# Decay scans moved into the experts' stage, query norms taken from transposed queries, and an inverse cut into unequal quarters

## The chip, the cores and the metric

One core of one Trainium2 chip runs the whole kernel. The metric is the device time of one launch in microseconds (us), lower is better. All times below are measured on the chip; the profile is one recorded execution.

## The reference, cut to what matters

The layer takes 4 sequences of 512 tokens with 256 features, normalises them, sends them through a gated delta rule with 16 heads (64 pairs of sequence and head) and through a mixture of experts, and multiplies the two results.

```python
xn = _layernorm(x)
mixed = silu(conv4(xn @ W_qkv)); q, k, v = split(mixed)
q = _l2norm(q) * DK ** (-0.5); k = _l2norm(k)     # x * rsqrt(sum(x*x) + 1e-6)
beta = sigmoid(xn @ W_b); g = -exp(A_log) * softplus(xn @ W_a + dt_bias)
def step(S, inp):                                  # 512 tokens, one after the other
    S = S * exp(g_t); kv_mem = k_t @ S
    delta = (v_t - kv_mem) * b_t
    S = S + outer(k_t, delta); return S, q_t @ S
o = scan(step) * silu(xn @ W_z)
s = (o * rsqrt(mean(o*o) + 1e-6) * norm_weight) @ W_out
g = silu(routed_experts(xn) + shared_expert(xn))   # 8 experts of 176, top 2; shared 352
out = x + s * g
```

The kernel cuts 512 tokens into 4 chunks of 128. Inside a chunk the products of the decays `exp(g)` between any two tokens form a triangular 128 x 128 matrix, and the recurrence becomes the solution of a triangular system, for which the inverse of a 128 x 128 triangular matrix is made from inverses of 32 x 32 blocks.

## The kernel before, in words

The program has two blocks of code, one after the other. Semaphores written by hand order all engines; each engine's instructions run in the order in which they are written.

**The front** (function `front`) normalises the tokens, computes decays and routing weights, and then runs the experts' stage (class `Moe`): 56 rounds (4 sequences x 14 tiles of 128 hidden units) of gate projection, up projection and down projection. Operands are split in a high and a low part on ScalarE (ACT) and GpSimd (POOL). The 14 weight tiles are loaded in the first 14 rounds through three buffers `WR`, by the queue of SyncE (SP); ACT's `split` waits for the tile, POOL's `weights` makes the low part and so frees the buffer. ACT splits the next sequence's tokens in round 4, behind that round's weight split, and POOL makes their low part in its round 2 (`tokens`), ahead of the low part `HL` of that round's hidden units, which TensorE (PE) needs for its down projection.

**The mixer** (function `mixer`) is a software pipeline of steps `t` = 0 to 82 over the 64 heads. In a step, head `a1 = t-1` is projected and convolved, head `a2 = t-2` gets its Gram matrices and decay masks, head `up = t-15` has its block inverses combined (`level`), head `hc = t-16` runs the recurrence over its four chunks (`solve`, `delta`, `outputs`, `state`, `state_in`, `residual`), and heads `yq`, `yh` (17, 18 back) are normed and multiplied by `W_out`. So steps 2 to 15 have no recurrence in them, steps 16 to 65 have everything, and steps 66 and later have no new heads.

VectorE (DVE) inverts the 32 x 32 blocks of eight heads together, column by column (`invert`; two instructions a column, `prod` into `TMP` and a subtraction into `XT`). The 31 columns are cut into 16 quarters by the table `COLUMNS`, and a step has four places for one quarter each, called `eliminate(0)` to `eliminate(3)`. Quarter 0 falls on `eliminate(1)` of a step with `t` = 2 mod 8, the last one on `eliminate(0)` of `t` = 6 mod 8. So of eight steps four (t = 2 to 5 mod 8) carry an elimination in three or four places, the fifth (6 mod 8) one quarter at its start, and three none. Below, the first four are called elimination steps, the other four plain steps; of the steps 18 to 65 there are 24 of each.

What the change touches in a step, before it:

- DVE starts with `decay`, a scan of 512 elements that makes the decay mask `E` (one buffer) out of `EB`, and copies 4 columns of `CB` into `GC`. `factors` then waits for PE's `sums`, adds 1e-6, takes the reciprocal, and multiplies by `beta` and the last decays of each chunk to get `be`. Both lie ahead of the first `residual`.
- PE's `sums` takes the squared norms of keys and queries as 8 products of a 128 x 128 block of squares with a column of ones. ACT makes the squares (`squared`).
- `turn_k`, `turn_v`: four transposes each through the bank `B_t`; ACT copies the result out (`keys`, `values`). `grams` writes the same bank.
- POOL waits for `be`, takes the root of the norms (`pow`), multiplies the transposed keys by `be` (here KD), makes the low part of the next weights (WL), and scales queries (QG), the output of an older head (OG) and the values (VS).

## Time and profile before

| | |
|---|---|
| median of 3 runs | 1915.05 us (1903.42 to 1915.16) |
| the profiled execution's own time | 1907.86 us |
| its span, first to last instruction | 1906.1 us |
| busy: PE, DVE, ACT, POOL | 86%, 62%, 46%, 37% of the span |

The page's 40 slices show the stages: the experts' stage with PE at 9 tenths, then some 250 us in which the granted TensorE clock stands at 7 tenths, then a long stretch with PE at 8 to 9 tenths, DVE at 5 to 8, and a tail in which DVE and POOL have little to do. Readings of the page's busy shares are means over these stages; the stages are read one by one below.

### The profile page before, as it was taken

Reading aid. Unit: us, or ns where it says so; the run is one execution under the profiler, and the core shown is the slowest. Engines: PE = TensorE matmul, PEld = TensorE weight load, DVE = VectorE, ACT = ScalarE, POOL = GpSimd, SP = SyncE. Lnnn points to the kernel's source line nnn. Section 1 sums busy time; section 2 is a strip of 40 time slices with the busy share of each in tenths; the row PEclk is TensorE's granted clock in tenths of the full one; section 3 lists DMA queues with packets and bytes.
Section 4 is the critical chain, followed back from the end, with each engine's and each line's share of the span. In section 5 each row is a group of like instructions: output and inputs, shape, how many; then the busy total and the mean of one; then the engine's idle time right before and its main releaser. Section 6 shows DMA issues by size and latency. Waiting matters only on the chain.

```text
span 1906.1 us, 34681 instructions
## 1 busy us (share of the span) xinstructions
PE 1634.6 (86%) x12256; PEld 1396.3 (73%) x12256; DVE 1178.1 (62%) x2528; ACT 881.8 (46%) x2243; POOL 704.7 (37%) x616
## 2 busy tenths in 40 slices
PE   4699999577769988988998899889889988987887
PEld 4487788466657877877887788778778877866775
DVE  6422222365686787678778866876887688645222
ACT  2432222343335555655565565556555555632442
POOL 0453322333334444434543344444344433411111
PEclk9999999777678999999999999999999999977999
DMA  3110000333547647655775665476566655543431
GB/s 119 56 57 12 12 12 0 115 119 127 152 117 227 180 152 213 205 172 164 204 217 154 192 195 169 163 210 204 167 187 202 212 152 173 164 147 123 116 116 45
DMA packets 238250, 272.60 MB, mean 143 GB/s; under 512 B 113920, under 2 KB 198400, under 8 KB 221696
## 3 DMA queue, kind: packets, MB, share of 16 engines
q1 hardware_dynamic: 238080, 270.39, 46.7%
q8 instruction: 100, 1.64, 0.4%
q14 instruction: 70, 0.57, 0.1%
HBM read 171.50 MB, written 98.83 MB: 142 GB/s over the span
## 4 chain that ended last, share of the span: by engine, by line
PE 49%; DVE 25%; issue 4%; ACT 3%; POOL 0%; DMA 0%; DVEq 0%; POOLq 0%; ACTq 0%
PE bank L738 11%; PE bank L761 5%; PE bank L891 5%; PE bank L781 5%; DVE mix_acc L1140 5%; DVE mix_xt L1243 4%; DVE mix_tmp L1241 4%; PE bank L867 3%; DVE mix_big L1173 3%; PE bank L805 3%; PE bank L852 3%; DVE mix_e L1149 3%; PE bank L744 2%; PE bank L840 2%; PE bank L872 2%
## 5 line engine op out<-in xcount | busy, mean ns | idle before, releaser
L1140 DVE SCALAR_TENSOR_TENSOR mix_acc<-bank,mix_cw,mix_acc 128x511 f32<-128x511 f32 (+2 forms) x576 | 429.3, 745 | 64.6 <-ACT mix_acc L993 54.2
L993 ACT ACTIVATE mix_acc<-bank,mix_cw 128x512 f32<-128x512 f32 x192 | 131.6, 686 | 259.8 <-PE bank L738 258.4
L1356 POOL TENSOR_TENSOR mix_rs<-mix_rs,mix_half 128x4 f32<-128x4 f32 x64 | 87.3, 1363 | 360.1 <-DVE mix_rs L1212 360.1
L1352 POOL TENSOR_TENSOR mix_big<-mix_big,mix_cb 128x512 f32<-128x512 f32 x64 | 81.4, 1272 | 330.1 <-PE bank L761 330.1
L738 PE MATMUL bank<-mix_xh,mix_wl 128*128 128x512 f32 x384 | 183.5, 478 | 16.5 <-POOL mix_wl L1345 14.5
L1059 ACT ACTIVATE mix_dl<-bank 128x128 f32<-128x128 f32 x256 | 70.9, 277 | 231.7 <-PE bank L867 231.1
L1197 DVE SCALAR_TENSOR_TENSOR mix_st<-mix_st,mix_gc,bank 128x128 f32<-128x128 f32 x128 | 44.5, 348 | 195.8 <-PE bank L878 195.8
L738 PE MATMUL bank<-mix_xl,mix_wh 128*128 128x512 f32 x384 | 162.4, 423 | 0.0
L738 PE MATMUL bank<-mix_xh,mix_wh 128*128 128x512 f32 x384 | 161.5, 421 | 0.0
L159 DVE TENSOR_TENSOR moe_h<-bank,moe_sg 128x512 f32<-128x512 f32 x56 | 38.7, 692 | 197.2 <-PE bank L238 157.5
L891 PE MATMUL bank<-mix_wo,mix_yt 128*128 128x256 f32 x512 | 158.2, 414 | 1.4 <-ACT mix_yt L1076 1.4
L867 PE MATMUL bank<-mix_r,mix_big 128*128 128x128 f32 x384 | 85.3, 304 | 64.8 <-DVE mix_r L1183 64.8
L761 PE MATMUL bank<-mix_big 128*128 128x256 f32 x512 | 135.0, 387 | 0.0
L867 PEld LDWEIGHTS bank<-mix_r,mix_big 128*128 128x128 f32 x384 | 64.6, 193 | 94.7 <-DVE mix_r L1183 87.5
L852 PE MATMUL bank<-mix_st,mix_big 128*128 128x128 f32 x384 | 91.1, 321 | 49.9 <-DVE mix_st L1193 49.7
L1336 POOL TENSOR_TENSOR mix_kq<-mix_kq,mix_half 128x4 f32<-128x4 f32 x64 | 64.9, 1014 | 170.0 <-DVE mix_be L1167 170.0
L195 POOL TENSOR_TENSOR moe_hl<-moe_h,moe_hh 128x512 fp32r<-128x512 f32 x56 | 71.9, 1283 | 149.4 <-ACT moe_hh L131 149.4
L805 PE MATMUL bank<-mix_wz,mix_xb 128*128 128x128 f32 x1024 | 125.3, 276 | 0.0
L1173 DVE SCALAR_TENSOR_TENSOR mix_big<-bank,mix_bb,mix_e 128x256 f32<-128x256 f32 x256 | 111.5, 478 | 20.6 <-PE bank L761 17.0
L1345 POOL TENSOR_TENSOR mix_wl<-mix_w,mix_wh 128x768 fp32r<-128x768 f32 x64 | 117.8, 1841 | 12.7 <-ACT mix_wh L986 12.7
L805 PEld LDWEIGHTS bank<-mix_wz,mix_xb 128*128 128x128 f32 x1024 | 120.0, 193 | 0.0
L142 ACT ACTIVATE moe_sg<-bank 128x512 f32<-128x512 f32 x56 | 33.5, 598 | 180.2 <-PE bank L205 180.2
(179 smaller groups left out, 4289.4 us busy)
## 6 DMA issues: line engine op xcount, KB each, us to landing
spill_scratch<-mix_big SPq DMA_DIRECT2D x64, 1024.0 KB, 5.0
mix_ld<-spill_scratch SPq DMA_DIRECT2D x64, 1024.0 KB, 6.4
mix_w<-in_W_heads SPq DMA_DIRECT2D x64, 384.0 KB, 5.4
mix_eb<-eg_rows_scratch SPq DMA_DIRECT2D x64, 256.0 KB, 4.3
mix_cb<-cum_rows_scratch SPq DMA_DIRECT2D x64, 256.0 KB, 5.0
masked_scratch<-mix_big SPq DMA_DIRECT2D x64, 256.0 KB, 2.4
mix_wz<-in_W_heads SPq DMA_DIRECT2D x64, 128.0 KB, 6.4
mix_wo<-in_W_out SPq DMA_DIRECT2D x64, 128.0 KB, 6.1
```

The source lines that it names most:

```text
L738: last = nc.tensor.matmul(PJ[m % 2][:], w[:, a % 2, k, j, :], v[:, x, k, :], start=(i == 0), stop=(i == len(parts) - 1))
L761: nc.tensor.matmul(B_t[:, 256 * (c % 2):256 * (c % 2) + 256], BIG[:, k, chunk(c)], BIG[:, k:q + 1:q - k, chunk(c)], start=True, stop=True) ...
L781: last = nc.tensor.matmul(SUMS[:, j:j + 1], src[:, chunk(c)], ONE[:], start=True, stop=True)
L805: last = nc.tensor.matmul(B_l[:, chunk(c)], xb[:, k, chunk(c)], WZ[:, n % 2, k, :], start=(k == 0), stop=(k == KT_ - 1))
L852: nc.tensor.matmul(B_c[:, chunk(1)], key(n)[:, chunk(c)], ST[:, c % 2], start=True, stop=True).then_inc(S["ks"], 1)
L867: nc.tensor.matmul(B_c[:, chunk(0)], u_of(n, c), rhs, start=True, stop=True).then_inc(S["dl"], 1)
L891: nc.tensor.matmul(B_y[c // 2][:, DM * (c % 2):DM * (c % 2) + DM], YT[:, n % 2, chunk(c)], WO[:, n % 3, :], start=(h == 0 and c % 2 == 0), ...
L993: nc.scalar.activation(ACC[:, j], PJ[m % 2][:], ACT.Copy, scale=CW[:, a % 4, NTAP * j + 3:NTAP * j + 4]).then_inc(S["t0"], 1)
L1140: nc.vector.scalar_tensor_tensor(out=ACC[:, j, i:NTOK], in0=PJ[m % 2][:, 0:NTOK - i], scalar=CW[:, a % 4, NTAP * j + 3 - i:NTAP * j + 4 - ...
L1173: nc.vector.scalar_tensor_tensor(out=BIG[:, k:q + 1:q - k, chunk(c)], in0=B_t[:, 256 * (c % 2):256 * (c % 2) + 256].rearrange("p (x n) -> ...
L1345: nc.gpsimd.tensor_tensor(WL[:, t % 2], W[:, t % 2], WH[:, t % 2].bitcast(FP32), ALU.subtract).then_inc(S["wl"], 1)
L1356: nc.gpsimd.tensor_tensor(rs[:, r], rs[:, r], half[:, 1, :], ALU.pow).then_inc(S["rsp"], 1)
```

## The change

Six things change together.

1. The 64 decay scans go into the experts' stage. DVE does one behind the products of each round (two in every seventh). SP loads the decays of head `a` into one of two buffers, waits for the scan, stores the mask in memory (`decay`) and loads the decays of head `a+2`. The weight loads of the first sequence stand between these, in one queue.
2. The mixer loads the finished mask `E` (two buffers) in place of `EB`; `GC` for all heads is loaded once, in front of the experts' stage.
3. `sums` and the full squares go. The queries are transposed like the keys (`turn_q`), and ACT takes the norms as 4 squares with a running sum for the keys (from the copied transposes) and 4 for the queries (from the bank). `grams(a, 0)` now waits for the queries' squares, since it writes the same bank.
4. On PE `turn_k` moves in front of `z`, `turn_q` stands behind `outputs(hc, 0)`; on ACT `keys` moves to the front and `values` behind the queries' `silu`.
5. On DVE `factors` moves behind `state(hc, 1)`, ahead of the last tap of the keys' convolution.
6. `COLUMNS` has unequal quarters: more columns at `eliminate(0)`, fewer at the other places.

```diff
@@ Moe.sync
-        for i in range(3, NHT):
-            sp.wait_ge(S["wh"], i - 2)
-            sp.wait_ge(S["wl"], i - 2)
-            sp.dma_start(self.WR[:, i % 3, :], self.D["moe_w"][i]).then_inc(self.s_raw[i % 3], 16)
...
+        def decay_in(a):
+            sp.dma_start(self.EB[:, a % 2], self.D["eg_rows"].rearrange("r t -> (r t)")
+                         [a * NTOK:(a + 1) * NTOK].partition_broadcast(P)).then_inc(self.s_eb[a % 2], 16)
+        decay_in(0)
+        decay_in(1)
+        for n in range(NBATCH * NHT):
+            tb, i = divmod(n, NHT)
+            if tb == 0 and i + 3 < NHT:
+                sp.wait_ge(S["wh"], i + 1)
+                sp.wait_ge(S["wl"], i + 1)
+                sp.dma_start(self.WR[:, i % 3, :], self.D["moe_w"][i + 3]).then_inc(self.s_raw[i % 3], 16)
+            for a in self.heads(n):
+                sp.wait_ge(S["sc"], a + 1)
+                sp.dma_start(self.D["decay"][a], self.E[:, a % 2]).then_inc(self.s_de[a % 2], 16)
+                if a + 2 < NHD:
+                    decay_in(a + 2)
+            if i == 5 and tb:
+                self.store(sp, tb - 1)
@@ Moe.vector, behind the products of a round
+            for a in self.heads(n):
+                dve.wait_ge(self.s_eb[a % 2], 16 * (a // 2) + 16)
+                if a >= 2:
+                    dve.wait_ge(self.s_de[a % 2], 16 * (a // 2))
+                nc.vector.tensor_tensor_scan(out=self.E[:, a % 2], data0=self.EB[:, a % 2], data1=self.ident4[:],
+                                             initial=0.0, op0=ALU.mult, op1=ALU.add).then_inc(S["sc"], 1)
@@ mixer
-COLUMNS = (0, 2, 4, 6, 8, 10, 11, 13, 15, 16, 18, 20, 22, 24, 26, 28, BL - 1)
+COLUMNS = (0, 2, 4, 5, 9, 10, 11, 12, 15, 16, 17, 19, 22, 23, 24, 26, BL - 1)
@@ mixer, tensor
+            def turn_q(a):
+                pe.wait_ge(S["si"], 3 * a + 2)
+                pe.wait_ge(S["kr"], a + 1)
+                turn(BIG[:, stage(a, QG), :], "tq")
             def grams(a, c0):
                 if c0 == 0:
-                    pe.wait_ge(S["si"], 3 * a + 2)
-                    pe.wait_ge(S["kr"], a + 1)
+                    pe.wait_ge(S["sq"], NCH * a + NCH)
...
-            def sums(a, n):
...
-                for i, src in enumerate((SQK, SQQ)):
-                    for c in range(NCH):
-                        j = NCH * i + c
-                        last = nc.tensor.matmul(SUMS[:, j:j + 1], src[:, chunk(c)], ONE[:], start=True, stop=True)
-                last.then_inc(S["ss"], 1)
@@ mixer, scalar
+            def squares_of_keys(a):
+                act.wait_ge(S["kr"], a + 1)
+                square(BIG[:, stage(a, KD), :], ssk[:, small(a)])
+                act.sem_inc(S["sk"], NCH)
+            def queries(a):
+                act.wait_ge(S["tq"], a + 1)
+                square(B_t, ssq[:, small(a)])
+                act.sem_inc(S["sq"], NCH)
@@ mixer, vector
-            def decay(a):
...
-            def factors(a, n):
...
+            def factors(a):
+                r = small(a)
+                dve.wait_ge(S["sk"], NCH * a + NCH)
+                link(nc.vector.tensor_scalar(kk[:, r], ssk[:, r], 1e-6, None, ALU.add))
+                link(nc.vector.reciprocal(bb[:, r], kk[:, r]))
+                link(nc.vector.tensor_tensor(bb[:, r], bb[:, r], beta[:, NCH * a:NCH * a + NCH], ALU.mult))
                 dve.wait_ge(S["eb"][a % 2], 32 * (a // 2) + 32)
+                nc.vector.tensor_tensor(be[:, r], bb[:, r], E[:, a % 2, P - 1:NTOK:P], ALU.mult).then_inc(S["be"], 1)
```

How it moves instructions is seen in the order on the engines, here at three places. `L` numbers are lines of the kernel in question, so they differ between the two.

DVE, from the end of one elimination step into the next: `mix_tmp` and `mix_xt` are the two instructions of a column, `mix_rs` is the norm of an older head, `mix_wo` the weights of the output, `mix_st` the state. Before, from the norm to the state:

```order
L1212 SCALAR_TENSOR_TENSOR mix_rs<-mix_sso,mix_eq 128x4
L1241 TENSOR_TENSOR mix_tmp<-mix_nb,mix_xt 128x240
L1243 TENSOR_TENSOR mix_xt<-mix_xt,mix_tmp 128x12x20
L1241 TENSOR_TENSOR mix_tmp<-mix_nb,mix_xt 128x247
L1243 TENSOR_TENSOR mix_xt<-mix_xt,mix_tmp 128x13x19
L1149 SCALAR_TENSOR_TENSOR mix_e<-mix_eb,ident 128x512
L1153 COPY mix_gc<-mix_cb 128x4
L1217 TENSOR_SCALAR mix_wo<-mix_wo,nw 128x256
L1241 TENSOR_TENSOR mix_tmp<-mix_nb,mix_xt 128x252
L1243 TENSOR_TENSOR mix_xt<-mix_xt,mix_tmp 128x14x18
```

and with the change, from the norm to the state:

```order
L1220 SCALAR_TENSOR_TENSOR mix_rs<-mix_sso,mix_eq 128x4
L1249 TENSOR_TENSOR mix_tmp<-mix_nb,mix_xt 128x240
L1251 TENSOR_TENSOR mix_xt<-mix_xt,mix_tmp 128x12x20
L1225 TENSOR_SCALAR mix_wo<-mix_wo,nw 128x256
L1249 TENSOR_TENSOR mix_tmp<-mix_nb,mix_xt 128x247
L1251 TENSOR_TENSOR mix_xt<-mix_xt,mix_tmp 128x13x19
L1249 TENSOR_TENSOR mix_tmp<-mix_nb,mix_xt 128x252
L1251 TENSOR_TENSOR mix_xt<-mix_xt,mix_tmp 128x14x18
L1249 TENSOR_TENSOR mix_tmp<-mix_nb,mix_xt 128x255
L1251 TENSOR_TENSOR mix_xt<-mix_xt,mix_tmp 128x15x17
L1201 COPY mix_st<-bank 128x128
```

The scan and the copy are gone from between the columns, and one column of four has gone from the quarter before `mix_wo` to the one behind it.

DVE, the same kind of step, from `state(hc, 1)` to `residual(hc, 2)`: `mix_acc` is the last tap of the keys' convolution, `mix_big` the two masks, `mix_r` the residual. Before:

```order
L1197 SCALAR_TENSOR_TENSOR mix_st<-mix_st,mix_gc,bank 128x128
L1140 SCALAR_TENSOR_TENSOR mix_acc<-bank,mix_cw,mix_acc 128x509
L1173 SCALAR_TENSOR_TENSOR mix_big<-bank,mix_bb,mix_e 128x2x128 x2
L1241 TENSOR_TENSOR mix_tmp<-mix_nb,mix_xt 128x256
L1243 TENSOR_TENSOR mix_xt<-mix_xt,mix_tmp 128x16x16
L1183 SCALAR_TENSOR_TENSOR mix_r<-bank,ncum,mix_ld 128x128
```

and with the change:

```order
L1205 SCALAR_TENSOR_TENSOR mix_st<-mix_st,gc,bank 128x128
L1171 TENSOR_SCALAR mix_kk<-mix_ssk 128x4
L1172 RECIPROCAL mix_bb<-mix_kk 128x4
L1173 TENSOR_TENSOR mix_bb<-mix_bb,beta 128x4
L1175 TENSOR_TENSOR mix_be<-mix_bb,mix_e 128x4
L1163 SCALAR_TENSOR_TENSOR mix_acc<-bank,mix_cw,mix_acc 128x509
L1181 SCALAR_TENSOR_TENSOR mix_big<-bank,mix_bb,mix_e 128x2x128 x2
L1249 TENSOR_TENSOR mix_tmp<-mix_nb,mix_xt 128x256
L1251 TENSOR_TENSOR mix_xt<-mix_xt,mix_tmp 128x16x16
L1191 SCALAR_TENSOR_TENSOR mix_r<-bank,ncum,mix_ld 128x128
```

The four small instructions of `factors` now stand between the state and the convolution's last tap, and `be`, for which POOL waits, comes just ahead of a column.

SP, the start of the experts' stage: `moe_raw` are weight tiles, `moe_eb` decays of one head, `decay_scratch` finished masks. Before:

```order
L304 DMA eg_rows_scratch<-er 128x128
L305 DMA cum_rows_scratch<-gr 128x128
L86 DMA moe_raw<-in_moe_w 128x896 x11
L89 DMA gate_scratch<-moe_gt 128x4x256 x4
L281 UNCONDITIONAL_BRANCH
```

and with the change:

```order
L341 DMA gc<-cum_last_scratch 128x256
L93 DMA moe_eb<-eg_rows_scratch 128x512 x2
L103 DMA moe_raw<-in_moe_w 128x896
L106 DMA decay_scratch<-moe_e 128x512
L93 DMA moe_eb<-eg_rows_scratch 128x512
L103 DMA moe_raw<-in_moe_w 128x896
L106 DMA decay_scratch<-moe_e 128x512
```

A weight tile is now issued behind the store of a mask, and so behind that mask's scan.

## Rows read from the trace of the kernel before

**Rows 1.** Windows: length, busy PE, PEld, DVE, ACT, POOL (instructions), clock, DMA share, GB/s.

```profile
70.00:339.00 269.00, 263.76 (x1389) 212.23 (x1388) 69.17 (x100) 82.31 (x151) 100.96 (x74) 1.00 0.08 24
361.00:605.00 244.00, 184.91 (x767) 153.13 (x767) 168.18 (x332) 97.12 (x163) 91.35 (x86) 0.72 0.46 139
1060.30:1083.50 23.20, 19.19 (x166) 16.45 (x165) 19.81 (x44) 11.62 (x32) 9.15 (x9) 1.00 0.68 201
1123.00:1142.40 19.40, 19.07 (x171) 16.99 (x170) 12.59 (x30) 12.03 (x33) 9.27 (x8) 1.00 0.67 187
```

**Rows 2.** Groups of instructions by line on DVE, all steps (busy, mean ns of one).

```profile
L1149 DVE TENSOR_TENSOR_SCAN mix_e<-mix_eb,ident 128x512 f32<-128x512 f32 x64 | 99.2, 1550 | 1.0
...
L1173 DVE SCALAR_TENSOR_TENSOR mix_big<-bank,mix_bb,mix_e 128x256 f32<-128x256 f32 x256 | 111.5, 478 | 20.6 <-PE bank L761 17.0
...
L1241 DVE TENSOR_TENSOR mix_tmp<-mix_nb,mix_xt 128x31 f32<-128x31 f32 (+15 forms) x248 | 94.1, 380 | 4.4
```

**Rows 3.** The chain that ended last, PE in a plain step (start, us, what).

```profile
1124.26 1.68 PE bank L781 x16
...
1127.88 0.44 PE bank L744 x4
```

**Rows 4.** Timeline of that plain step (start, us, engine, line, operation).

```profile
1127.92 0.69 ACT L993 ACTIVATE mix_acc<-bank,mix_cw 128x512 f32<-128x512 f32 x1 [3.03 <-PE bank L738]
...
1132.09 0.39 PE L878 MATMUL bank<-mix_dl,mix_ld 128*128 128x128 f32 x2
...
1132.51 0.35 DVE L1197 SCALAR_TENSOR_TENSOR mix_st<-mix_st,mix_gc,bank 128x128 f32<-128x128 f32 x1 [1.57 <-PE bank L878]
...
1132.78 0.74 DVE L1140 SCALAR_TENSOR_TENSOR mix_acc<-bank,mix_cw,mix_acc 128x509 f32<-128x509 f32 x1
...
1133.65 0.48 PE L738 MATMUL bank<-mix_xh,mix_wl 128*128 128x512 f32 x1
```

**Rows 5.** Timeline of two elimination steps, DVE and POOL.

```profile
1007.70 0.62 DVE L1241 TENSOR_TENSOR mix_tmp<-mix_nb,mix_xt 128x87 f32<-128x87 f32 x1
...
1013.68 1.04 POOL L1327 TENSOR_TENSOR mix_og<-mix_og,mix_rs 128x512 f32<-128x512 f32 x1
...
1013.79 2.00 DVE L1149 TENSOR_TENSOR_SCAN mix_e<-mix_eb,ident 128x512 f32<-128x512 f32 x1
...
1014.67 1.96 POOL L1327 TENSOR_TENSOR mix_big<-mix_big,mix_kq 128x512 f32<-128x512 f32 x1
...
1015.72 0.94 DVE L1153 COPY mix_gc<-mix_cb 128x4 f32<-128x4 f32 x1
...
1019.16 0.17 DVE L1167 TENSOR_TENSOR mix_be<-mix_bb,mix_e 128x4 f32<-128x4 f32 x1
...
1020.78 1.04 POOL L1327 TENSOR_TENSOR mix_big<-mix_big,mix_be 128x512 f32<-128x512 f32 x1
...
1021.78 1.84 POOL L1345 TENSOR_TENSOR mix_wl<-mix_w,mix_wh 128x768 fp32r<-128x768 f32 x1
```

**Rows 6.** The chain in an early step without recurrence.

```profile
425.60 0.63 ACT mix_big L1010
...
426.25 0.64 ACT mix_sqq L1023
...
427.13 3.55 PE bank L781 x16
...
430.68 2.77 PE bank L738 x6
```

**Rows 7.** Timeline of the experts' rounds 2 and 3, ACT.

```profile
80.73 0.60 ACT L142 ACTIVATE moe_sg<-bank 128x512 f32<-128x512 f32 x1 [1.30 <-PE bank L205]
...
85.53 0.60 ACT L142 ACTIVATE moe_sg<-bank 128x512 f32<-128x512 f32 x1 [2.75 <-PE bank L205]
```

**Rows 8.** DMA issues (count, KB each, median us from issue to landing).

```profile
moe_raw<-in_moe_w SPq DMA_DIRECT2D x14, 448.0 KB, 3.3
...
mix_ld<-spill_scratch SPq DMA_DIRECT2D x64, 1024.0 KB, 6.4
```

132 lines of the change are left out of this document (52 added, 80 removed), and 2 rows, old and new, of the table S.

## The prediction

> **What bounds the kernel now.** I read the page's 40 slices first, to cut the run into stages; then the windows of each stage and of two single steps; then the chain that ended last, in one step of each kind; then the timelines of those steps. The reader should see four regimes [rows 1]. In the experts' stage PE is busy for 263.8 of 269 us and DVE for 69: PE sets the pace. In the steps without recurrence PE is busy for 185 of 244 us at a granted clock of 0.72, DVE for 168: neither is full, a chain through all engines bounds. A plain step takes 19.40 us and PE works for 19.07 of them. An elimination step takes 23.20 us, DVE works for 19.81, PE for 19.19: DVE and PE take turns, and DVE is the longer part. The chain says the same: in the plain step it stays on PE, and 1.68 us of it are the column sums [rows 3]. The sum below is made against the profiled execution, 1907.9 us, which lies 7 us under the median of the three runs and inside their spread; a difference under 1% (19 us) can't be told from none here.
>
> **Experts' stage.** The scans add 64 x 1.55 us to DVE [rows 2], some 99 us in 269 where DVE worked for 69, so as work they are hidden under PE. Their transfers are a matter of one buffer's round: scan, store, load of the next but one, landing. For a store and a load of 256 KB I take 4 to 5 us, since 448 KB land in 3.3 and 1024 KB in 6.4 [rows 8]; with the scan that is under 7 us for two heads, and two heads come every 8.4 us (269 us / 64 x 2). That is hidden too. What is not hidden is the queue of SP: weight tile `i+3` is now issued behind the scan of round `i-1`, while before it ran ahead. In the first rounds this closes a path: scan 0, then tile 4, its split, `silu`, products, scan 2, then tile 6, its split, then the split of the next tokens, and only behind these the low part of round 2, for which PE waits. Two scans (1.5 each) and two landings are new in this path. In one string the three transfers are 960 KB, nearest to the 6.4 us row; the lone tile's 3.3 is the other end. ACT's old waits for PE, 1.30 and 2.75 us [rows 7], absorb a part. So 2 x (1.5 + 6.4) - 4.05 = 12 us, between 2 x (1.5 + 3.3) - 4.05 = 6 and 16 (a stall of that length before PE, restarting at the lower clock). **+12.** Later tiles meet the same path with a round of slack, and no more is lost. The extra stores and the wait ahead of `GC` stand behind loads that are already there: nothing, or 2 us if the first tile is late.
>
> **Steps 2 to 15, no recurrence.** Here the chain runs through ACT's `silu` of the queries (0.63), their square (0.64) and 16 sums at the lower clock (3.55), then the keys' projection (2.77) [rows 6]. The squares and sums, 4.2 us, and the `silu`, which now comes ahead of `values` while DVE still masks, leave the chain: -4.8. In their place come the keys' copy, which `turn_q` must wait for (some 0.6, as the `silu` of the same 512 columns), and `turn_q` itself, 0.9 (twice the 0.44 of four transposes at the upper clock [rows 3]). The keys' 4 squares and the queries' 4 run on ACT beside the projection. `factors`, four small instructions of 0.17 at 0.2 us each, now lies inside the keys' convolution; beside it runs the queries' projection, so about 0.4 of it shows. That gives -2.9 a step. But the end of such a step ran at the upper clock before; if PE with less work does not get there, the values' projection and a Gram pair cost 1.4 + 0.9 more, and -0.6 is left. The rows show both clocks in one step and do not say which comes: I take the middle, -1.8, for 13 steps: **-23** (-8 to -38).
>
> TensorE's clock is the point at which the Trainium skill speaks against this change. The windows show 0.72 where PE waits in each step and 1.00 where it does not [rows 1]. "TensorE: Matmul & The Clock Gate", section "HAM oscillation — how this bites in real kernels", says that an array which waits between its bursts falls back to the lower clock each time; by that rule thinner steps stay there, this term is -8 and the sum 1915.
>
> **Plain steps.** PE loses the sums, 1.68, and gains one group of transposes, 0.44 [rows 3]: -1.24. ACT, with 1.3 us more of squares, had 3.03 us of waiting just there [rows 4]. What is late next is the values' projection. It needs the bank of the keys' convolution, whose last tap (DVE, 1132.78 to 1133.52) ended 0.13 us before the projection began at 1133.65, 1.56 after `outputs(hc, 1)` [rows 4]. `factors` now stands between the state (1132.51) and that tap: 0.8 later, so PE waits 0.65. Behind it nothing else waits, for the masks' and the residual's path has the 1.4 us of the projection as cover. Net -0.6 a step; -1.2 if the wait is covered, +0.2 if 1.4 us of it show. Three more such steps (15 to 17) cost and gain the same: -2 with the above's rounding.
>
> **Elimination steps.** First the part from the residual of the last chunk to the next state. Today OG (1.04, from 1013.68), the scan, VS and the copy take turns, until 1016.66: the scan needs 2.00, VS 1.96, a copy of four columns 0.94 [rows 5]. By their busy times scan and copy free 2.9 us. But their length is mostly waiting for POOL: with them gone, OG and VS still hold 2 x 1.04 = 2.1 of the 3.0 us if a column's instructions are held in the same way, and the rows say they are: an instruction on 87 elements took 0.62 beside a POOL multiplication, where the mean over all sizes is 0.38 [rows 2, 5]. So 0.9 us goes, and 0.2 for the first of `factors`: -1.1 at each of four places in eight steps. The new quarters bring 1, 0, 1 and 2 more columns there, at 2 x 0.38 = 0.75: +3.0. Together -1.4 in eight steps.
>
> The Trainium skill has this as a rule: "SBUF — State Buffer", section "Who interferes with whom", says that a DVE instruction with two inputs in SBUF and a GpSimd instruction that reads SBUF exclude each other for their whole length. The trace agrees (0.94 us for four columns); taken at the rows' busy times instead, these places would save 3.1 each.
>
> Next, from the state to the residual of chunk 2. `factors` adds 0.7 there in each of the four steps: 2.8. And `be`, for which POOL waits, now comes late: KD follows `be` by 1.62 us and takes 1.04, WL comes right behind with 1.84 [rows 5]. State 0.27, three of `factors` 0.6, then 1.62: KD starts 2.5 us after the state. The column of this place starts after state, `factors`, tap (0.74) and two masks (0.48 each [rows 2]): 2.4 to 2.8 us after it, depending on how far instructions overlap. I take the column as first by a hair. Then KD falls between its two instructions: +1.04 in three steps. In the step with the clearing of `XT` the columns come later and WL is in front: +1.84. Two of the four places lose a column: -1.5. Together 2.8 + 3.1 + 1.8 - 1.5 = +6.2 in eight steps. The next place loses a column in two steps: -1.5.
>
> So eight steps change by -1.4 + 6.2 - 1.5 - 4 x 0.6 = +0.9; with six such groups **+5** (-35 to +38). What DVE saves in work is given back where it collides with POOL and where `factors` now stands. Steps 66 and on have the same columns in other places of one chain: nothing, within 3 us.
>
> **Sum.** 1907.9 + 12 - 23 - 2 + 5 = **1900 us**, no change that a measurement can tell.
>
> **Rivals.**
> *No collisions.* If POOL's and DVE's instructions fall beside each other, each of the four places saves 2.9 + 0.2 = 3.1, and KD and WL cost nothing: -12.4 + 3.0 + (2.8 - 1.5) - 1.5 - 2.4 = -12 in eight steps, -72 in all: 1907.9 + 12 - 25 - 72 = 1823. For it: the conversions of PSUM operands ran beside POOL undisturbed, and POOL's times shift with the step. Against: rows 5. It decides at whether the columns start outside OG and VS.
> *The lower clock stays* in steps 2 to 15: 1915.
> *POOL goes first.* If KD starts before the column rather than 0.1 us behind it, WL, not KD, falls between the column's two instructions: 1.84 more in three steps of eight, 18 steps, +33: 1933, slower. The starts 2.5 against 2.4 to 2.8 speak for it; that the old rows show overlaps of a tenth or so at each instruction speaks against it.
> *The scans wait.* If a store and a load take over 7 us together, DVE waits in front of each pair of scans and PE behind it: at 9.5 us, 64 / 2 x (9.5 + 1.5 - 8.4) = +83: 1983. Against it: the DMA share in this stage is 0.08 [rows 1].
>
> **How the numbers follow.** Chances: forecast 0.48, no collisions 0.22, lower clock 0.11, POOL first 0.14, scans wait 0.05. The forecast's own range is 1880 to 1920, and a third of it lies more than 1% under the median (1896). Faster by over 1%: 0.22 + 0.15 = 0.37. Slower by over 1% (over 1934): half of POOL first, the scans, and a little for the upper ends adding up: 0.18. The rest, 0.45, within 1%. The range leaves out the lower half of the no-collision case and the waiting scans: 1833 to 1938.
>
> **What would show it.** Experts' stage: one wait of PE of 5 to 10 us about 25 us after its start, for the low part of hidden units, and the rest as before. Early steps: 14 to 17 us each, with the keys' copy and `turn_q` in the chain. Plain steps: 18.5 to 19 us, PE idle in front of the values' projection, ended by the last tap of the keys' convolution. Elimination steps: about 23.5 us, columns of 1 us and more beside KD and WL. The forecast fails if the column's instructions run beside POOL's at their plain lengths, or if the plain steps show no wait for that tap.

## The result, and the profile after

The changed kernel takes 1918.36 us (median of 20 runs, 1906.45 at best), the kernel before 1911.31 (20 runs): a ratio of 1.0031, 95% interval 1.0018 to 1.0043. One of the changed kernel's 20 runs, at 2525.57 us and a granted clock of 0.563, is a slow one and stands outside the ratio. The changed kernel is slower by 0.3%: inside the range, and less than the 1% by which the prediction drew the line, but on the other side of zero than the forecast of 1900. The profiled execution took 1910.12 us with a span of 1908.3, so it stands 8 us under its median, as the one of before stood 3 under the median of now 20 runs. The two spans differ by 2.3 us. By stages, from starts on PE and DVE in the two traces (differences of the unrounded times):

| stage (from, to) | before, us | after, us | difference | forecast |
|---|---|---|---|---|
| up to the mixer's first projection | 350.4 | 367.7 | +17.3 | +12 |
| then to the first projection of step 15 (steps 2 to 15 below) | 240.8 | 208.6 | -32.2 | -23 |
| then to the state of step 18 | 53.0 | 51.0 | -1.9 | -2 |
| then to the state of step 66 (48 full steps) | 1041.1 | 1058.9 | +17.8 | +5 |
| to the end | 220.8 | 222.1 | +1.3 | 0 |
| span | 1906.1 | 1908.3 | +2.3 | -8 |

So a change of nothing is a sum of parts between -32 and +18. That it came out near the forecast is in part luck: the early steps gained 9 us more than forecast, and the experts' stage and the full steps together lost 18 more. The windows of the changed kernel show them, against [rows 1] (length, busy PE, PEld, DVE, ACT, POOL, clock, DMA share, GB/s; experts' stage, steps without recurrence, an elimination step, a plain step):

```profile
70.00:356.00 286.00, 268.28 (x1389) 215.63 (x1388) 153.41 (x164) 82.33 (x151) 110.41 (x74) 0.98 0.45 143
378.00:592.00 214.00, 148.76 (x614) 111.39 (x613) 149.16 (x305) 117.56 (x366) 91.60 (x86) 0.80 0.52 159
1028.90:1052.30 23.40, 18.71 (x156) 15.63 (x156) 19.62 (x41) 14.24 (x50) 9.15 (x8) 1.00 0.58 190
1116.20:1135.00 18.80, 18.10 (x158) 15.68 (x158) 11.50 (x26) 13.35 (x47) 8.38 (x9) 1.00 0.57 193
```

In the experts' stage PE does 268 us of work in 286, where 264 stood in 269. In the early steps PE has less to do (149 of 214 us) and still the granted clock is higher, 0.80 against 0.72. The plain step is 0.6 us shorter.

**Experts' stage.** PE's waits for POOL there (total us, times, longest); the kernel before has neither row:

```profile
PE bank L252 <- POOL moe_hl L228: 10.3, 3, 6.0
PE bank L238 <- POOL moe_wl L213: 2.1, 3, 0.8
```

The two long waits (start, us, what, idle before):

```profile
85.93 0.58 PE L252 MATMUL bank<-moe_wh,moe_hl 128*128 128x256 f32 x1 [3.80 <-POOL moe_hl L228]
103.87 0.58 PE L252 MATMUL bank<-moe_wh,moe_hl 128*128 128x256 f32 x1 [6.05 <-POOL moe_hl L228]
```

The queue of SP at its start, where before the first weight tile was issued at 66.15:

```profile
66.59 0.43 SPq L339 DMA_DIRECT2D cum_last_scratch<-gr  x1
75.11 0.32 SPq L341 DMA_DIRECT2D gc<-cum_last_scratch  x1
75.48 0.91 SPq L93 DMA_DIRECT2D moe_eb<-eg_rows_scratch  x2
76.48 0.38 SPq L103 DMA_DIRECT2D moe_raw<-in_moe_w  x1
82.05 0.32 SPq L106 DMA_DIRECT2D decay_scratch<-moe_e  x1
```

SP stands from 67 to 75 us for the stores ahead of `GC`; the weight tile comes 10 us later than before, and the next behind the mask of scan 0.

**Steps 2 to 15.** The chain in one step (start, us, what), against [rows 6]:

```profile
436.07 1.09 PE bank L777 x4
437.15 2.22 PE bank L771 x6
439.40 0.70 ACT mix_acc L1013
...
442.18 0.17 DVE mix_be L1175
442.34 0.66 DVE mix_acc L1163
...
448.35 0.64 PE bank L777 x4
449.01 0.61 ACT mix_big L1036
449.75 1.09 PE bank L777 x4
```

The 3.55 us of sums and the 0.64 of the square are gone; the keys' copy (0.61) and `turn_q` (1.09) stand in their place, and the projection takes 2.22 where it took 2.77.

**Full steps.** From the starts on DVE, means over the six steps of each kind, before to after, us:

| t mod 8 | residual 1 to state 1 | state 1 to residual 2 | state 2 to residual 3 | last output to next state | whole step |
|---|---|---|---|---|---|
| 2 | 3.36, 3.36 | 4.04, 6.11 | 4.13, 4.47 | 6.80, 6.24 | 26.03, 28.61 |
| 3 | 3.36, 3.37 | 3.36, 3.99 | 3.13, 3.13 | 7.48, 5.98 | 23.31, 22.43 |
| 4 | 3.36, 3.37 | 2.62, 4.02 | 4.09, 3.18 | 7.33, 6.84 | 23.37, 23.38 |
| 5 | 3.36, 4.70 | 3.30, 3.92 | 3.72, 3.05 | 7.91, 7.82 | 24.27, 25.46 |
| 6 | 3.55, 5.36 | 1.70, 2.39 | 1.88, 1.88 | 4.29, 2.79 | 17.95, 19.08 |
| 0 (plain) | 3.36, 3.36 | 1.70, 2.39 | 1.88, 1.88 | 4.29, 2.79 | 19.40, 18.80 |

Two columns need a closer reading: the first, where nothing was forecast to move, and the second, which is the price of `factors` and of POOL. The two kinds left out, 7 and 1 mod 8, are plain too and take 19.43 and 19.75 us before, 19.12 and 19.59 after. The timeline of DVE and POOL at t = 42 (2 mod 8) shows the second, against [rows 5]:

```profile
1160.06 0.35 DVE L1205 SCALAR_TENSOR_TENSOR mix_st<-mix_st,gc,bank 128x128 f32<-128x128 f32 x1 [0.92 <-PE bank L898]
...
1161.01 0.74 DVE L1163 SCALAR_TENSOR_TENSOR mix_acc<-bank,mix_cw,mix_acc 128x509 f32<-128x509 f32 x1
...
1162.54 1.04 POOL L1332 TENSOR_TENSOR mix_big<-mix_big,mix_be 128x512 f32<-128x512 f32 x1
...
1163.54 1.80 POOL L1350 TENSOR_TENSOR mix_wl<-mix_w,mix_wh 128x768 fp32r<-128x768 f32 x1
...
1163.82 1.56 DVE L1249 TENSOR_TENSOR mix_tmp<-mix_nb,mix_xt 128x31 f32<-128x31 f32 x1
1165.42 0.19 DVE L1251 TENSOR_TENSOR mix_xt<-mix_xt,mix_tmp 128x31 f32<-128x31 f32 x1
```

A product of 31 elements takes 1.56 us while WL runs until 1165.34; its subtraction, behind WL, takes 0.19. That WL is the reason is shown by experiment 6. The first column is seen on PE, four steps later, at the start of t = 46 (6 mod 8):

```profile
1255.53 0.79 PE L874 MATMUL bank<-mix_st,mix_big 128*128 128x128 f32 x2 [3.25 <-DVE mix_st L1201]
...
1256.55 0.63 PE L771 MATMUL bank<-mix_xl,mix_wh 128*128 128x512 f32 x1
```

PE stood 3.25 us for the state, behind the five columns, and then its products of 512 columns take 0.63 us where those of a plain step take 0.40. At t = 22, in the first of the six groups, the same stop was not followed by this:

```profile
727.34 0.49 PE L874 MATMUL bank<-mix_st,mix_big 128*128 128x128 f32 x2 [3.23 <-DVE mix_st L1201]
...
727.90 0.39 PE L771 MATMUL bank<-mix_xl,mix_wh 128*128 128x512 f32 x1
```

The windows of the 6 us behind the state of t = 44, 45 and 46, and then of t = 22, say the same by the clock. The kernel before had 1.00 behind the first three; its window at t = 46 is the last line:

```profile
1207.00:1213.00 6.00, 5.30 (x52) 4.41 (x51) 4.29 (x12) 3.69 (x8) 1.41 (x3) 1.00 0.87 290
1230.30:1236.30 6.00, 5.67 (x47) 4.69 (x47) 2.66 (x9) 1.48 (x4) 0.00 (x0) 0.72 0.97 351
1255.20:1261.20 6.00, 5.67 (x16) 4.66 (x17) 2.03 (x5) 0.86 (x2) 0.00 (x0) 0.50 0.99 333
727.00:733.00 6.00, 4.96 (x51) 4.16 (x51) 3.71 (x12) 2.17 (x6) 0.66 (x1) 1.00 1.01 313
1263.30:1269.30 6.00, 5.36 (x53) 4.67 (x54) 4.24 (x12) 2.27 (x7) 4.04 (x4) 1.00 0.99 317
```

Behind t = 46 the clock stands at 0.50, the lower level, 1.2 GHz, for the whole window. In a plain step the one wait is the forecast one, PE for the keys' tap:

```profile
1105.38 0.49 PE L771 MATMUL bank<-mix_xh,mix_wl 128*128 128x512 f32 x1 [0.37 <-DVE mix_acc L1163]
```

### The profile page after: what moved, and what is told of

Read it like the earlier page. It is cut to its first block, busy times and chain, and to the rows that moved or that the text cites. A ratio compares the mean times of both kernels' runs of the same rounds, so it can differ in the third digit from the quotient of the medians.

```text
span 1908.3 us, 34032 instructions
## 1 busy us (share of the span) xinstructions
PE 1579.8 (83%) x11488; PEld 1311.0 (69%) x11488; DVE 1204.9 (63%) x2464; ACT 968.2 (51%) x3139; POOL 677.1 (35%) x615
## 3 DMA queue, kind: packets, MB, share of 16 engines
q8 instruction: 93, 1.52, 0.3%
## 4 chain that ended last, share of the span: by engine, by line
PE 44%; DVE 29%; issue 4%; ACT 3%; POOL 0%; DMA 0%; DVEq 0%; ACTq 0%; POOLq 0%
PE bank L771 10%; DVE mix_acc L1163 7%; DVE mix_tmp L1249 6%; DVE mix_xt L1251 5%; PE bank L911 5%; PE bank L798 5%; PE bank L777 4%; PE bank L887 3%; DVE mix_big L1181 3%; PE bank L827 3%; PE bank L874 2%; PE bank L862 2%; PE bank L892 2%; PE bank L898 2%; PE bank L902 2%
## 5 line engine op out<-in xcount | busy, mean ns | idle before, releaser
L1341 POOL TENSOR_TENSOR mix_kk<-mix_kk,mix_half 128x4 f32<-128x4 f32 x64 | 64.5, 1008 | 479.8 <-DVE mix_be L1175 479.8
L1360 POOL TENSOR_TENSOR mix_rs<-mix_rs,mix_half 128x4 f32<-128x4 f32 x64 | 67.7, 1058 | 349.2 <-DVE mix_rs L1220 349.2
L1205 DVE SCALAR_TENSOR_TENSOR mix_st<-mix_st,gc,bank 128x128 f32<-128x128 f32 x128 | 44.5, 348 | 203.3 <-PE bank L898 203.3
L798 PE MATMUL bank<-mix_big 128*128 128x256 f32 x512 | 144.1, 408 | 1.2 <-ACTq L1046 1.2
L1191 DVE SCALAR_TENSOR_TENSOR mix_r<-bank,ncum,mix_ld 128x128 f32<-128x128 f32 x192 | 66.8, 348 | 111.2 <-PE bank L874 109.4
L771 PEld LDWEIGHTS bank<-mix_xh,mix_wl 128*128 128x128 f32 x384 | 80.3, 209 | 76.8 <-DVE mix_acc L1163 50.8
L228 POOL TENSOR_TENSOR moe_hl<-moe_h,moe_hh 128x512 fp32r<-128x512 f32 x56 | 75.9, 1357 | 154.4 <-ACT moe_hh L158 154.4
L1249 DVE TENSOR_TENSOR mix_tmp<-mix_nb,mix_xt 128x31 f32<-128x31 f32 (+15 forms) x248 | 121.7, 491 | 4.5
L874 PEld LDWEIGHTS bank<-mix_st,mix_big 128*128 128x128 f32 x384 | 65.3, 199 | 80.2 <-DVE mix_st L1201 70.4
```

The source lines that it names most:

```text
L771: last = nc.tensor.matmul(PJ[m % 2][:], w[:, a % 2, k, j, :], v[:, x, k, :], start=(i == 0), stop=(i == len(parts) - 1))
L798: nc.tensor.matmul(B_t[:, 256 * (c % 2):256 * (c % 2) + 256], BIG[:, k, chunk(c)], BIG[:, k:q + 1:q - k, chunk(c)], start=True, stop=True) ...
L874: nc.tensor.matmul(B_c[:, chunk(1)], key(n)[:, chunk(c)], ST[:, c % 2], start=True, stop=True).then_inc(S["ks"], 1)
L1249: link(nc.vector.tensor_tensor(prod, bc(NB[:, j:j + 1, j + 1:BL], [P, j + 1, m]), bc(XT[:, 0:j + 1, j:j + 1], [P, j + 1, m]), ALU.mult))
```

## The experiments

All edits are made to the changed kernel unless it is said otherwise. Where a stretch is named, it is one of the table above, measured in the same way. Ratios are to the kernel before, run again beside each batch (medians 1908.5 to 1911.3 us), so a difference between the medians of two experiments is uncertain by 2 or 3 us from this alone.

**1. Old quarters.**

```diff
-COLUMNS = (0, 2, 4, 5, 9, 10, 11, 12, 15, 16, 17, 19, 22, 23, 24, 26, BL - 1)
+COLUMNS = (0, 2, 4, 6, 8, 10, 11, 13, 15, 16, 18, 20, 22, 24, 26, 28, BL - 1)
```

> The changed kernel with the old, nearly even quarters of the block inverse. Theory A: the five columns (and four, at t = 3 mod 8) that now stand together ahead of the first state keep PE waiting up to 3.25 us there, the clock falls, and the next matrix products run at the lower clock. Then with the old quarters the stretch from the first residual to the second state goes back from 4.70 and 5.36 us (t = 5 and 6 mod 8) to about 3.4 and 3.6, some 3.5 us in eight steps, 21 us in all: a median near 1897, and the stretches of lower clock in the 48 full steps fall from 16 with 82 us to about 6 with 20 us. Theory B, that of the prediction: where the columns stand is worth nothing in sum, since a column costs about 0.75 us on either side of the state; then the median stays within 5 us of 1918.

Measured: 1943.71 us, ratio to before 1.0169 (1.0146 to 1.0193). Both theories missed. What A said of its stretch came out (4.70 to 3.36 and 5.36 to 3.64), but state 1 to residual 2 grew to 6.25 and 6.19 in t = 3 and 5 mod 8, where it was 3.99 and 3.92, and there the clock fell instead (residual 2 to state 2 then takes 4.01 and 4.15 us, where it was 2.61): 19 stretches of lower clock with 106 us. The timeline at t = 43 shows what a second column there costs, DVE and POOL:

```profile
1213.70 0.36 DVE L1249 TENSOR_TENSOR mix_tmp<-mix_nb,mix_xt 128x207 f32<-128x207 f32 x1
1213.79 1.17 POOL L1332 TENSOR_TENSOR mix_big<-mix_big,mix_be 128x512 f32<-128x512 f32 x1
...
1214.09 1.09 DVE L1251 TENSOR_TENSOR mix_xt<-mix_xt,mix_tmp 128x207 f32<-128x207 f32 x1
...
1214.92 1.93 POOL L1350 TENSOR_TENSOR mix_wl<-mix_w,mix_wh 128x768 fp32r<-128x768 f32 x1
...
1215.22 1.87 DVE L1249 TENSOR_TENSOR mix_tmp<-mix_nb,mix_xt 128x220 f32<-128x220 f32 x1
```

The first column waits for KD, the second for WL. The new quarters, with one column in that place, avoid the second wait. So with `factors` where they are, the new quarters are worth 27 us of the 48 full steps (1058.9 against 1085.9).

**2. Factors in front.**

```diff
-                if live(a2):
-                    factors(a2)
                 if live(a1):
                     conv(a1, KEY, (3,))
...
                 if live(hc):
                     state(hc, 0)
+                if live(a2):
+                    factors(a2)
                 if live(hc):
                     residual(hc, 1)
```

> The changed kernel with the four small instructions of the factors ahead of the first residual, not behind the second state. Theory A: between second state and second residual they cost 0.7 us in every step, and because the scaling of the keys on POOL then comes late, it and the low part of the weights fall on the column behind it (0.67 us in three and 1.37 us in one of eight steps). Moved to the front they fill a wait that is there anyway (0.87 us in elimination steps, 2.8 us in plain steps): plain steps from 18.80 to about 18.3 us, eight steps -7.5 us, 48 steps -45, the steps without recurrence -8: a median near 1865. Rival B: the keys' squares on ACT end too late for the front (1.7 us after the state in a plain step), DVE stands there and everything behind it is late: plain steps of 19 us and more, a median of 1918 to 1935.

Measured: 1848.06 us, ratio 0.9668 (0.9647 to 0.9688): theory A, and more. Plain steps take 18.18 us. State 1 to residual 2 goes to 4.04, 2.54, 2.61 and 2.51 in the elimination steps, 1.4 to 2.1 less, and the 48 full steps from 1058.9 to 996.0. In a step with t = 2 mod 8 the keys' squares are ready 1.6 us after the state, in a wait that DVE has there anyway, and KD and WL are over before the columns:

```profile
1123.00 0.17 DVE L1171 TENSOR_SCALAR mix_kk<-mix_ssk 128x4 f32<-128x4 f32 x1 [1.32 <-ACTq L1041]
...
1126.63 1.82 POOL L1350 TENSOR_TENSOR mix_wl<-mix_w,mix_wh 128x768 fp32r<-128x768 f32 x1 [0.37 <-ACT mix_wh L1006]
...
1130.66 0.19 DVE L1249 TENSOR_TENSOR mix_tmp<-mix_nb,mix_xt 128x31 f32<-128x31 f32 x1
```

**3. Late scans.**

```diff
-        return range(NHD * n // (NBATCH * NHT), NHD * (n + 1) // (NBATCH * NHT))
+        k, r = max(0, n - NHT), (NBATCH - 1) * NHT
+        return range(NHD * k // r, NHD * max(0, n + 1 - NHT) // r)
...
+        for i in range(3, NHT):
+            sp.wait_ge(S["wh"], i - 2)
+            sp.wait_ge(S["wl"], i - 2)
+            sp.dma_start(self.WR[:, i % 3, :], self.D["moe_w"][i]).then_inc(self.s_raw[i % 3], 16)
+        masks()
         decay_in(0)
         decay_in(1)
```

`masks` is the load of `GC` with its wait; the weight loads inside the loop are gone.

> The changed kernel with the 64 scans in rounds 14 to 55 of the experts' stage, and the weight tiles and then the load of the last decays issued ahead of them. Theory A: all of the 17.3 us by which the first projection of the mixer comes later (367.7 against 350.4 us) is the queue of SP: the fourth weight tile behind the load of the last decays (PE waits 3.8 us), the next ones behind scans (6.05 us and some smaller waits), and the lower clock after each. Then the first projection is back at 350 to 352 us and the median near 1901. Rival B: the scans and their 32 MB of transfers slow the stage themselves; then, three scans in two rounds now, the first projection stays later than 358 us and the median above 1908.

Measured: 1894.46 us, ratio 0.9928 (0.99 to 0.9955). The first projection comes at 354.3; of the 17.3 us 13.4 are gone, and PE's waits for the low part have shrunk from 10.3 us to 1.3. This lies between A's 350 to 352 and B's 358, near A: the same scans, three in two rounds, cost PE nearly nothing.

**4. All three.**

> All three edits together: old quarters, factors in front, late scans. If the three causes are separate, the gains add: 1918 - 21 - 53 - 17 = 1827 us. If the first two are one cause (whatever keeps DVE behind in the elimination steps), their sum is nearer to the larger of the two and the median is 1848 or more. If the prediction's view holds (place of the columns and collisions neutral), only the late scans remain: about 1901.

Measured: 1810.72 us, ratio 0.9474 (0.945 to 0.9497), the fastest kernel of the study, 5% under the kernel before. The parts do not add: +25 for the old quarters, -70 and -24 would give 1849. With factors in front the old quarters are the better ones: the full steps take 982.0 us against 996.0 with the new ones, since nothing collides behind state 1 any more (3.35 and 3.30 us in t = 3 and 5 mod 8, with two columns) and PE's stops are shorter.

**5. Scans only.** The kernel before, with the first two parts of the change (in the mixer, for the scan and the copy, in the main this; the buffers and waits that go with it are left out):

```diff
-                for t, d in ((EB, "eg_rows"), (CB, "cum_rows")):
+                sp.dma_start(E[:, a % 2], D["decay"][a]).then_inc(S["eb"][a % 2], 16)
...
-                if live(a2):
-                    decay(a2)
```

> The kernel before with the first two parts of the change alone: scans in the experts' stage, finished masks loaded, one load of the last decays; sums, squares, factors, ACT's order and quarters are the old ones. Theory A (each part acts where the trace of the changed kernel shows it): the first projection comes 17 to 20 us later; the steps without recurrence gain nothing, since the scan lay beside PE's sums there and the gain of 34 us came from the norms; plain steps stay at 19.40; ahead of the first state each elimination step loses 1.4 us (scan and copy), -5.6 in eight steps, -34; nothing collides behind the second state (4.04, 3.36, 2.62, 3.30 us as before). Together 1910 + 18 - 34 = 1894. Rival B: the scan was part of the chain of the early steps, and its absence, not the norms, gave the gain there: then steps 2 to 15 lose 15 us or more here as well, and the median is 1880 or less.

Measured: 1895.1 us, ratio 0.9935 (0.9915 to 0.9956), where A said 1894. Steps 2 to 15 take 239.5 us (240.8 before): their gain comes from the other four parts, not from the scan. Plain steps stay at 19.35, and the stretch to the next state in t = 2 to 5 mod 8 is 5.60, 6.24, 6.17 and 6.71, 1.16 to 1.24 less than before. The full steps take 1009.1 us. So the other four parts, as they stood, cost the kernel 23 us (18 by the ratios).

**6. POOL in another order.**

```diff
-                    by_token(BIG[:, stage(a2, KD), :], be[:, r]).then_inc(S["kd"], 1)
...
                     nc.gpsimd.tensor_tensor(g, g, CB[:, a2 % 2], ALU.mult).then_inc(S["qg"], 1)
+                    by_token(BIG[:, stage(a2, KD), :], be[:, r]).then_inc(S["kd"], 1)
+                if live(t):
+                    pool.wait_ge(S["wh"], t + 1)
+                    nc.gpsimd.tensor_tensor(WL[:, t % 2], W[:, t % 2], WH[:, t % 2].bitcast(FP32),
+                                            ALU.subtract).then_inc(S["wl"], 1)
```

> The changed kernel with one other order on POOL: the scaling of the keys and the low part of the weights stand behind the scaling of the queries. Theory A (a column's product and a POOL multiplication hold each other up): the stretch from second state to second residual, 6.11, 3.99, 4.02 and 3.92 us in t = 2 to 5 mod 8, falls by 1.4 and three times 0.7 to 4.7, 3.3, 3.3 and 3.25, and the stretch from third state to third residual (4.47, 3.13, 3.18, 3.05) grows by 1 us or more in each, since both now follow the queries' scaling onto the columns there. Rival B (the first columns are long for another reason, their place or the memory they read): neither stretch moves by more than 0.2 us. The median itself is no test: the low part of the weights comes late for the next projection in the steps without recurrence, which alone may cost 20 us.

Measured: 1909.27 us, ratio 1.001 (0.9997 to 1.0023). Theory A, to the tenth for the first of its two stretches: state 1 to residual 2 falls to 4.73, 3.27, 3.30 and 3.20, and state 2 to residual 3 grows to 5.73, 3.85, 3.90 and 3.77, by 0.7 to 1.3 where 1 or more was expected. The early steps lost nothing by it (206.9 us), against the fear of 20. At t = 42 the column of 31 elements is short again, and the wait has gone with KD and WL to the next columns:

```profile
1162.42 0.19 DVE L1249 TENSOR_TENSOR mix_tmp<-mix_nb,mix_xt 128x31 f32<-128x31 f32 x1
...
1168.35 1.05 POOL L1332 TENSOR_TENSOR mix_big<-mix_big,mix_be 128x512 f32<-128x512 f32 x1
...
1168.54 0.97 DVE L1251 TENSOR_TENSOR mix_xt<-mix_xt,mix_tmp 128x87 f32<-128x87 f32 x1
...
1169.36 1.80 POOL L1355 TENSOR_TENSOR mix_wl<-mix_w,mix_wh 128x768 fp32r<-128x768 f32 x1
...
1169.54 1.75 DVE L1249 TENSOR_TENSOR mix_tmp<-mix_nb,mix_xt 128x112 f32<-128x112 f32 x1
```

**7. Two columns elsewhere.**

```diff
-COLUMNS = (0, 2, 4, 5, 9, 10, 11, 12, 15, 16, 17, 19, 22, 23, 24, 26, BL - 1)
+COLUMNS = (0, 2, 4, 5, 9, 10, 11, 12, 15, 16, 18, 19, 22, 23, 25, 27, BL - 1)
```

> The changed kernel with two of its 31 columns in other places: one from behind the norm (t = 4 mod 8) and one from ahead of the first state (t = 6 mod 8) go behind the queries' masks (t = 4 and 5 mod 8), where a second column costs 0.9 us. Theory A (PE's stop ahead of the first state lowers the clock): the stops, 2.26 and 3.24 us in the changed kernel, become 1.4 and 2.3, near the 1.5 and 2.1 of the kernel before; so the stretch from first residual to second state in t = 5 mod 8 goes from 4.70 to 3.4, and in t = 6 mod 8 from 5.36 to between 3.6 and 4.4. The columns themselves change sides at the same price. That is -2.3 to -3.1 in eight steps, -14 to -19 in all: a median of 1899 to 1904. Rival B (the long stretches come from something else in the change, the queries' squares or transposes): no change, 1915 to 1921.

Measured: 1901.48 us, ratio 0.9954 (0.9935 to 0.9973), inside A's span and 17 us under the changed kernel (15 by the ratios). The profiled executions show less of it, 1051.3 us for the full steps against 1058.9, 7.6 less: the one of the changed kernel lies 8 us under its median, that of this kernel 4 over. The stretch of t = 5 mod 8 is 3.36 as expected; that of t = 6 only came to 4.89, since the stop before it is still 2.32 us; and 0.5 us each came back between residual 2 and state 2 at t = 7, and behind residual 3 at t = 4. The windows behind the states of t = 45 and 46:

```profile
1229.40:1235.40 6.00, 5.30 (x53) 4.37 (x52) 4.23 (x12) 4.01 (x10) 1.30 (x3) 1.00 0.99 329
1253.60:1259.60 6.00, 5.67 (x48) 4.73 (x48) 2.68 (x9) 1.47 (x4) 0.00 (x0) 0.74 0.97 329
```

**8. Six places in a step** (experiment 4 with two more places; `COLUMNS` then has 24 parts, one column in each new place that is used):

```diff
                     conv(a1, KEY, (1, 2))
+                eliminate(1)
                 if live(hc):
                     state(hc, 1)
...
                     conv(a1, QRY, (1, 2))
+                eliminate(3)
                 if live(hc):
                     state(hc, 2)
```

> Late scans and factors in front as in the best kernel so far (1811), and two more places in each step for columns: behind the first two taps of the keys' convolution, where DVE waits 1.5 us for the second state, and behind the first two of the queries', where it waits about 1. Seven of the 31 columns stand there, one each. If these waits are free (what is read from the trace), seven columns of about 0.8 us leave the busy places: -5.6 in eight steps, -34 in all: near 1778. If the scaling of the keys on POOL, which now runs just there, holds each such column for its 1.04 us, half of it is lost: about 1795. If the later second state is what counts, slower than 1811.

Measured: 1814.68 us, ratio 0.951 (0.9481 to 0.9539), no gain over 1810.72 (the intervals overlap). The waits were not free: the full steps took 989.1 us, against 982.0 in experiment 4, while the steps from 66 on fell from 225.0 to 210.1. Residual 1 to state 1 grew from 3.34 to 4.75, 4.85 and 4.68 in the three steps with a column there, since KD and WL run at that time; at t = 43:

```profile
1136.39 1.04 POOL L1338 TENSOR_TENSOR mix_big<-mix_big,mix_be 128x512 f32<-128x512 f32 x1
...
1137.01 0.65 DVE L1253 TENSOR_TENSOR mix_tmp<-mix_nb,mix_xt 128x207 f32<-128x207 f32 x1
...
1137.39 1.96 POOL L1356 TENSOR_TENSOR mix_wl<-mix_w,mix_wh 128x768 fp32r<-128x768 f32 x1
...
1137.69 1.89 DVE L1255 TENSOR_TENSOR mix_xt<-mix_xt,mix_tmp 128x207 f32<-128x207 f32 x1
```

**9. The fourth tile first** (`fourth` issues it; the loop goes on with the fifth).

```diff
+                moe.fourth(sp)
                 sp.wait_ge(s_st, 16 * (6 + NBATCH))
```

> The changed kernel with one edit on SP: the fourth weight tile is issued ahead of the wait for the stored decays and of the load of the last decays. Theory A: this wait held the tile from 66.2 to 76.5 us, PE's first stop (3.80 us, at 85.9) goes away, and with it part of the lower clock that followed: the first down projection is back at 82.4 to 83 us, the first projection of the mixer comes 4 to 8 us sooner (360 to 364), the median is near 1912. Rival B: the tile is no sooner of use, because the later tiles wait for the scans anyway, and the stop only moves to the next round: the first projection stays within 2 us of 367.7.

Measured: 1916.27 us, ratio 1.0044 (1.0023 to 1.0064): rival B. The first down projection is back at 82.7 us (85.9), but the stop moved and grew:

```profile
PE bank L255 <- POOL moe_hl L231: 11.6, 3, 7.3
```

The first projection comes at 369.6, against 367.7. So the load of `GC` is not a cost of its own; the scans in SP's queue are.

**10. A shorter last quarter** (experiment 4 with `COLUMNS = (0, 2, 4, 6, 9, 11, 12, 14, 16, 17, 19, 21, 23, 25, 27, 29, BL - 1)`):

> The best kernel so far (late scans, factors in front, old quarters: 1811) with one column less in the last quarter, ahead of the state of t = 6 mod 8, and one more in the one of t = 3 mod 8. PE's stop of 1.92 us there falls to about 1.2, that of t = 3 rises from 0.82 to 1.6, under the length at which no lower clock followed. If the clock is what counts, the stretch from first residual to second state at t = 6 goes from 4.15 to 3.4: -0.8 in eight steps, a median near 1806. If the columns merely change sides: 1811.

Measured: 1818.95 us, ratio 0.9524 (0.9508 to 0.9541). The stretch at t = 6 went to 3.34 as expected, but the one at t = 4 rose from 3.34 to 3.89, with lower clock behind a stop of only 1.50 us, and the full steps took 983.7 us (982.0): neither of the two expectations. The other 5 to 6 us are in the steps from 66 on (230.5 against 225.0), which no run explains.

## Why the prediction was wrong, by its steps

**The step that failed** is the sum of the elimination steps: "Together -1.4 in eight steps", with "at 2 x 0.38 = 0.75: +3.0" for the columns moved ahead of the state. It priced them as work of DVE alone and put what they do to PE's clock at nothing. The work was well enough sized: the stretch from the last output to the next state changed by -0.56, -1.50, -0.49 and -0.09, -2.6 in all. What was missing is what PE does while it waits for them. It stops for longer, and behind the longer stops the clock mostly falls. PE's longest idle time between the last output and the next state, and the time at lower clock in the 6 us behind that state (means over six steps, from the trace's instructions and clock records):

| kernel | t = 2 | t = 3 | t = 4 | t = 5 mod 8 |
|---|---|---|---|---|
| before | 1.00, 0 | 1.68, 0 | 1.52, 0 | 2.10, 0.57 |
| 5, scans only | 0, 0 | 0.43, 0 | 0.25, 0 | 0.91, 0 |
| 1, old quarters | 0.82, 0 | 1.46, 0 | 1.34, 0 | 1.92, 0.57 |
| after | 1.66, 0 | 1.40, 0 | 2.26, 2.84 | 3.24, 4.94 |
| 7, two columns elsewhere | 1.67, 0 | 1.40, 0 | 1.23, 0 | 2.32, 3.41 |
| 4, all three | 0.82, 0 | 1.47, 0 | 1.35, 0 | 1.92, 1.71 |

The scans' absence shortens the stops by 1.0 to 1.3 us (before to 5). The third to fifth parts of the change, by which PE has less to do there, lengthen them again by 0.8 to 1.1 (5 to 1), and the new quarters change them by +0.84, -0.06, +0.92 and +1.32 (1 to after).

The price stands in the first stretch of the next steps: +1.34 at t = 5 and +1.81 at t = 6, with 0.20 more ahead of it at t = 6, together 3.4 us in eight steps; with 0.56 between residual 2 and state 2 at t = 2, where the time at the lower clock goes from 1.4 to 2.8 us, it is 3.9, or 23 us in six groups. Without it the full steps would have gained 6. The 0.32 at t = 7 has another cause: two of its six steps (t = 31 and 47) took 4.25 us at the upper clock, where PE waited 0.6 us for ACT's `delta`, behind the split of the next sequence's tokens.

That the price is the clock's, and neither the stop's nor the columns', is seen in the single steps. In the traces of all kernels but experiment 8, which has columns inside this stretch, the first stretch at t = 3 to 6 mod 8 took 3.1 to 3.4 us in every step without lower clock, and 4.4 to 6.0 us in every step with more than 0.5 us of it between state 0 and state 1. In the changed kernel t = 21 and 22 had the stops of 2.27 and 3.23 us without a fall of the clock, and took 3.37 and 3.36 us. In the kernel before, t = 30 had a fall behind its 2.11 us and took 4.49, where the five others took 3.35 to 3.37. Experiment 7 shows the price by itself, though not its whole size: with two of 31 columns moved, the 1.34 went to nothing and the 1.81 to 1.34, and the full steps fell by 7.6 us in the trace, the median by 17.

**Experts' stage: +17.3 for +12.** The mechanism was the forecast one (weight tiles behind scans, PE waiting for the low part of the hidden units; 6.05 us at 103.9 is the forecast stop). The forecast 12 is about what PE waited there for POOL, 10.3 and 2.1 us. The term was mis-sized by the clock, which the sum had only in its upper bound: it fell in both long stops, 6.8 us each at the lower level by the clock records. Of these, 8.6 us lie behind the stops, which at half the clock is an estimated 4.3 us. The load of `GC` was put at "nothing, or 2 us" while SP stood 8 us for it; that moved the first stop to 85.93, but by experiment 9 it is not a sum of its own.

**Steps 2 to 15: -32.2 for -23**, inside the bounds of -8 to -38. The scans did not give it (experiment 5: -1.3 with them alone); the removed squares and sums are gone from the chain, 4.2 us a step, but their share was not measured apart from the new orders. The open question was the clock, and the answer was the far end: 0.80 for 0.72 [rows 1], so the rival of the lower clock is out. By the rule that the prediction took from "TensorE: Matmul & The Clock Gate", section "HAM oscillation — how this bites in real kernels", of the Trainium skill, the thinner steps would have stayed lower; the trace says otherwise: PE works for 149 of 214 us, 185 of 244 before, and is granted more. The case in that section of the Trainium skill is an array whose wait is longer than its burst of work, and over this stage PE works for longer than it waits. PE waits no less in sum (65 us of the one window, 59 of the other), but in shorter pieces: it has 6 stops of 1.7 us and more there, and had 26. That this is why the clock is higher was not tried. In the full steps, where a stop grew, the clock did fall behind it.

**Plain steps: -0.6 for -0.6** at t = 0 mod 8, by the steps given: 1.50 us less to the next state, 0.69 more between state 1 and residual 2, PE waiting 0.37 us for the keys' tap. The three other kinds miss it: -0.31 at t = 7, -0.16 at t = 1, and +1.13 at t = 6, which pays for the stop.

**Behind state 1: +4.7 in eight steps for +6.2** (2.07, 0.63, 1.40, 0.62 in the second stretch). `factors` and the collisions were priced at 10.3 us in eight steps with the plain ones, 62 in all; moving `factors` away gave 63 (experiment 2), 54 of it in this stretch. That a DVE instruction with two inputs in SBUF and a POOL instruction exclude each other, "SBUF — State Buffer", section "Who interferes with whom", in the Trainium skill, was the right reading: experiment 6 moved the collision and its price, 0.7 and 1.4 us, from one place to another. The rival "no collisions" is out by this. (The copy of four columns that the prediction gave for the rule has one input; the columns' products have two.) "POOL goes first" did not come true with one column in that place (at t = 44 the column starts at 1190.30, KD at 1190.38), but did in experiment 1 with two: a second column waits 1.87 us for WL.

**Scans: -0.9 at each of four places, measured 1.2** (experiment 5, where `factors` stays; with its first instruction the forecast was -1.1). Its -32 us in the full steps is a gain that the change was given and lost again, most of it where `factors` went: with `factors` in front (experiment 2) the full steps take 996.0 us, under the 1009.1 of experiment 5. "The scans wait" is out: DVE stood 7.5 us for their transfers in the whole stage (rows below).

## What to carry to other kernels

When work is moved off an engine, read at the place it leaves which other engine now stops for longer, and look there for the granted clock of the next stretch: the price of a stop is not only its length. A small instruction that releases another engine belongs where it releases that engine beside work of another kind: four instructions of 0.2 us cost 63 us in one place and nothing in another, and decided which split of the columns was the better. Transfers that share an in-order queue with loads on the path go behind them, not between.
